# Turning the normalised fp8 pixels of two FFNs by a transposing DMA instead of TensorE

### What does this kernel compute?

```python
# --- layer 0 ---
x = x + _L0_conv_ref(_ln_c(x), ...)          # patches 3x3, scores against 512 masks, argmax, MLP
t = _to_tokens(x)
t = t + _L0_ffn_ref(_ln_t(t), W1, b1, W2, b2)
# --- layer 1 ---
x = x + _L1_conv_ref(_ln_c(x))               # x / (2 + 1e-4 * box5x5(sum x^2)) ** 0.75
t = t + _L1_ffn_ref(_ln_t(t), W1, b1, W2, b2)

def _qlinear(x, W, b):                       # q_mul: 5 exponent, 2 mantissa bits; q_acc: 5, 10
    y = q_acc(jnp.einsum('bsk,nk->bsn', q_mul(x), q_mul(W)))
    return q_acc(y + q_mul(b))
# ffn: h = relu(_qlinear(x, W1, b1)); y = _qlinear(h, W2, b2)
```

### What was edited?

The pixels of `x8` are stored as interleaved pairs: `x8[p, a, c, t]` is channel c of pixel 2a + t, so that two fp8 values make one 16-bit element. One transposing DMA per FFN and tile, issued by SyncE, turns the five blocks of 128 x 128 such elements into `xT[c, a, p]`. TensorE reads the moving operand of the hidden products from there in fp8 with a step of two bytes, in column groups of 512, 512 and 128. The transposing matmuls, their PSUM units and ScalarE's copies are gone, so an FFN has 11 units instead of 14.

```diff
-UNITS = G + HC * G + 2
+PAIRS = J // 2 + 1
+COLUMNS = [(0, 512), (512, 1024), (1024, J * P)]
+UNITS = HC * G + 2
...
-                self.x8 = sb(f"{name}_x8", [P, J, C], F8)
-                self.xT = sb(f"{name}_xT", [P, J * P], BF16)
+                self.x8 = sb(f"{name}_x8", [P, PAIRS, P, 2], F8)
+                self.xT = sb(f"{name}_xT", [P, PAIRS, P], F16)
+                self.turned = sem(f"{name}_turned")
...
+            def turn(ffn, tile):
+                sp.wait_ge(ffn.x8_ready, tile + 1)
+                hold(sp, passed["sync"])
+                wait_past(sp, ffn.filled, tile * UNITS)
+                hold(sp, passed["sync"])
+                sp.dma_start_transpose(ffn.xT[:, :, :], ffn.x8[:].rearrange("p a c t -> p (a c t)").bitcast(F16)
+                                       ).then_inc(ffn.turned, 16)
             def body(k):
+                if k.rear is not None:
+                    turn(ffn1, k.rear)
                 if k.fs is not None:
                     load_tokens(k.fs, k.p)
                     load_pixels(k.fs, k.p)
+                if k.back is not None:
+                    turn(ffn0, k.back)
                 if k.rtail is not None:
...
-                    if u < G:
-                        if u == 0:
-                            pe.wait_ge(ffn.x8_ready, tile + 1)
-                        hold(pe, passed["tensor"])
-                        for i in range(J // G):
-                            last = pe.matmul(bank[0:C, i * P:(i + 1) * P], ffn.x8[:, u * G + i, :],
-                                             ident_b[:, :], start=True, stop=True)
+                    if u < HC * G:
+                        c, g = divmod(u, G)
+                        if u == 0:
+                            pe.wait_ge(ffn.turned, (tile + 1) * 16)
+                        hold(pe, passed["tensor"])
+                        c0, c1 = COLUMNS[g]
+                        pairs = ffn.xT[:, c0 // (2 * P):(c1 + P) // (2 * P), :].bitcast(F8).rearrange(
+                            "p a (x t) -> p a t x", t=2)
+                        if g == G - 1:
+                            pairs = pairs[:, :, 0:1, :]
+                        last = pe.matmul(bank[:, 0:c1 - c0], w1q[:, ffn.layer, c * P:(c + 1) * P], pairs,
+                                         start=True, stop=True)
...
-                    if u < G:
-                        last = copy(ffn.xT[0:C, u * GW:(u + 1) * GW], bank[0:C, 0:GW])
-                    elif u < G + HC * G:
-                        c, g = divmod(u - G, G)
-                        last = copy(ffn.hid[:, c, g * GW:(g + 1) * GW], bank[:, 0:GW])
+                    if u < HC * G:
+                        c, g = divmod(u, G)
+                        c0, c1 = COLUMNS[g]
+                        last = copy(ffn.hid[:, c, c0:c1], bank[:, 0:c1 - c0])
...
-                    last = nc.scalar.activation(ffn.x8[:, j, :], x[:, j, :], ACT.Identity, bias=bias_c[:, j:j + 1],
+                    last = nc.scalar.activation(ffn.x8[:, j // 2, 0:C, j % 2], x[:, j, :], ACT.Identity, bias=bias_c[:, j:j + 1],
```

More of the change, by code:

```diff
@@ L280, in __init__ @@
                 self.p = known % 2
+                self.tail_p, self.back_p, self.rear_p = ((known + PARTS[x]) % 2 for x in ("tail", "back", "rear"))
                 self.q = 1 - self.p
@@ L379, in _, with fill @@
             pe.wait_ge(w_act, 1)
-            def fill(ffn, tile, first, units):
+            def fill(ffn, tile, tp, first, units):
                 for u in range(first, first + units):
                     pe.wait_ge(ffn.taken, tile * UNITS + u + 1)
-                    bank = banks[:, ffn.bank + u % 2, :]
-                    if u < G:
+                    bank = banks[:, ffn.bank + (tp + u) % 2, :]
+                    if u < HC * G:
+                        c, g = divmod(u, G)
                         if u == 0:
-                            pe.wait_ge(ffn.x8_ready, tile + 1)
+                            pe.wait_ge(ffn.turned, (tile + 1) * 16)
                         hold(pe, passed["tensor"])
-                        for i in range(J // G):
-                            last = pe.matmul(bank[0:C, i * P:(i + 1) * P], ffn.x8[:, u * G + i, :],
-                                             ident_b[:, :], start=True, stop=True)
-                    elif u < G + HC * G:
-                        c, g = divmod(u - G, G)
[L396 to L400, removed]
+                        c0, c1 = COLUMNS[g]
[5 more added lines that the diff above has]
+                                         start=True, stop=True)
                     else:
@@ L498, in hidden_units @@
                     if tile is not None:
-                        fill(ffn, tile, G + first, units)
+                        fill(ffn, tile, k.back_p if ffn is ffn0 else k.rear_p, first, units)
                 scores(0, 2)
                 if k.tail is not None:
-                    fill(ffn0, k.tail, G + HC * G, 2)
+                    fill(ffn0, k.tail, k.tail_p, HC * G, 2)
                 if k.f3 is not None:
                     mlp_turn(k.f3)
-                if k.rear is not None:
-                    fill(ffn1, k.rear, 0, G)
                 if k.lrn is not None:
@@ L535, in body @@
                 scores(6, 7)
-                if k.back is not None:
-                    fill(ffn0, k.back, 0, G)
                 hidden_units(ffn0, k.back, 0, 2)
@@ L546, in body @@
                 if k.rear is not None:
-                    fill(ffn1, k.rear, G + HC * G, 2)
+                    fill(ffn1, k.rear, k.rear_p, HC * G, 2)
                 window_sums(k, 10, WINDOW_PARTS)
@@ L566, in _, with take @@
             last.then_inc(w_act, 1)
-            def take(ffn, tile, first, units):
+            def take(ffn, tile, tp, first, units):
                 for u in range(first, first + units):
                     act.wait_ge(ffn.filled, tile * UNITS + u + 1)
-                    bank = banks[:, ffn.bank + u % 2, :]
-                    if u < G:
-                        last = copy(ffn.xT[0:C, u * GW:(u + 1) * GW], bank[0:C, 0:GW])
-                    elif u < G + HC * G:
-                        c, g = divmod(u - G, G)
-                        last = copy(ffn.hid[:, c, g * GW:(g + 1) * GW], bank[:, 0:GW])
+                    bank = banks[:, ffn.bank + (tp + u) % 2, :]
+                    if u < HC * G:
+                        c, g = divmod(u, G)
+                        c0, c1 = COLUMNS[g]
+                        last = copy(ffn.hid[:, c, c0:c1], bank[:, 0:c1 - c0])
                     else:
@@ L583, in take, with norm @@
                     last.then_inc(ffn.taken, 1)
-            def norm(ffn, x, scale_c, bias_c, j0=0, j1=J):
+            def norm(ffn, tile, x, scale_c, bias_c, j0=0, j1=J):
+                if j0 == 0:
+                    wait_past(act, ffn.turned, tile * 16)
                 hold(act, passed["scalar"])
                 for j in range(j0, j1):
-                    last = nc.scalar.activation(ffn.x8[:, j, :], x[:, j, :], ACT.Identity, bias=bias_c[:, j:j + 1],
+                    last = nc.scalar.activation(ffn.x8[:, j // 2, 0:C, j % 2], x[:, j, :], ACT.Identity, bias=bias_c[:, j:j + 1],
                                                 scale=scale_c[:, j:j + 1], saturate=False)
@@ L616, in norm1 @@
                     act.wait_ge(x3_rest_ready, k.pre + 1)
-                norm(ffn1, x3[:, k.pre3], cols[k.q][:, 2, :], cols[k.q][:, 3, :], j0, j1)
+                norm(ffn1, k.pre, x3[:, k.pre3], cols[k.q][:, 2, :], cols[k.q][:, 3, :], j0, j1)
             def body(k):
@@ L621, in take_hidden @@
                     if tile is not None:
-                        take(ffn, tile, G + first, units)
+                        take(ffn, tile, k.back_p if ffn is ffn0 else k.rear_p, first, units)
                 if k.tail is not None:
-                    take(ffn0, k.tail, G + HC * G, 2)
+                    take(ffn0, k.tail, k.tail_p, HC * G, 2)
                 lrn_pixels(k, 0, 1)
@@ L629, in body @@
                     copy(inpT[:, :], ps_a[0:D1, 0:P]).then_inc(inpT_ready, 1)
-                if k.rear is not None:
-                    take(ffn1, k.rear, 0, G)
                 lrn_pixels(k, 1, 2)
@@ L661, in body @@
                     act.wait_ge(x1_ready, k.back + 1)
-                    norm(ffn0, x1[k.p], roots[k.p][:, 0, :], nb1)
+                    norm(ffn0, k.back, x1[k.p], roots[k.p][:, 0, :], nb1)
                 norm1(k, 0, 3)
-                if k.back is not None:
-                    take(ffn0, k.back, 0, G)
                 for u in range(0, 4, 2):
@@ L670, in body @@
                 if k.rear is not None:
-                    take(ffn1, k.rear, G + HC * G, 2)
+                    take(ffn1, k.rear, k.rear_p, HC * G, 2)
                 norm1(k, 5, J)
@@ L691, in _ @@
             nc.vector.memset(wc[:], 0.0)
-            for operand in (*xc, wcT, winT, w1q, ffn0.xT, ffn1.xT):
+            for ffn in (ffn0, ffn1):
```

(4 more changed lines are left out.)

### Where does the old version spend its time?

The page is one execution under the profiler, slowest core; times in us unless marked ns, Lnnn a source line. Parts: engine busy times, 40 slices in busy tenths (PEclk is TensorE's granted clock), DMA queues, the critical chain, the costliest instruction groups (busy, mean ns, idle before and its releaser), DMA issues. The chain is left out here.

```text
span 3777.3 us, 82608 instructions
## 1 busy us (share of the span) xinstructions
PE 3088.5 (82%) x17928; PEld 1696.7 (45%) x17928; DVE 3090.0 (82%) x11127; ACT 2897.7 (77%) x7558; POOL 2554.5 (68%) x3993
## 2 busy tenths in 40 slices
PE   5888888888888888888888888888888788888755
PEld 2444444444444444444444444444444444444432
DVE  6888989888888888888898888989888888888731
ACT  0444888877787887778788787888878787788877
POOL 2555777766777677677777776776777667777753
PEclk9999999999999999999999999999999999999855
DMA  2111111111111111112111111111111111111000
GB/s 81 45 44 37 55 56 58 60 49 54 54 56 53 58 55 58 50 48 63 50 54 58 49 59 53 55 59 49 55 58 53 50 58 54 54 54 54 23 29 33
DMA packets 64737, 197.81 MB, mean 52 GB/s; under 512 B 11391, under 2 KB 14632, under 8 KB 64168
## 3 DMA queue, kind: packets, MB, share of 16 engines
q1 hardware_dynamic: 53928, 172.76, 14.3%
q0 software_dynamic: 10240, 18.89, 2.0%
HBM read 134.60 MB, written 57.02 MB: 51 GB/s over the span
## 5 line engine op out<-in xcount | busy, mean ns | idle before, releaser
L422 PE MATMUL banks<-wcT,xc 128*128 128x512 f32 x2304 | 1264.9, 653 | 141.6 <-DVE mx L772 98.3
L556 ACT ACTIVATE ffn_hid<-banks 128x384 f16<-128x384 f32 x2304 | 1026.9, 487 | 313.5 <-PE banks L399 289.4
L772 DVE TENSOR_REDUCE mx<-banks 128x1 f32<-128x512 f32 x1152 | 771.9, 684 | 248.7 <-PE banks L422 239.5
L399 PE MATMUL banks<-ffn_xT,w1q 128*128 128x384 bf16 x2304 | 684.8, 351 | 182.8 <-ACT ffn_hid L556 137.4
L1044 POOL TENSOR_TENSOR ffn_f<-ffn_y,b2q 128x864 f16<-128x864 f16 x256 | 469.3, 1833 | 412.8 <-DVE nb L757 331.8
L422 PEld LDWEIGHTS banks<-wcT,xc 128*128 128x128 f32 x2304 | 431.7, 206 | 388.1 <-issue 193.5
L399 PEld LDWEIGHTS banks<-ffn_xT,w1q 128*128 128x128 bf16 x2304 | 230.6, 100 | 803.7 <-ACT ffn_hid L556 589.1
L1047 POOL TENSOR_TENSOR x<-x,ffn_f 128x864 f32<-128x864 f32 (+1 forms) x256 | 472.9, 1847 | 66.3 <-POOL ffn_f L1044 66.3
L863 DVE TENSOR_SCALAR ffn_hid<-ffn_hid,b1q 128x1152 f16<-128x1152 f16 x768 | 413.7, 550 | 122.4 <-ACT ffn_hid L556 122.4
L590 ACT ACTIVATE ffn_x<-x,cols 128x96 fp8e5<-128x96 f32 x1152 | 461.3, 456 | 0.0
L556 ACT ACTIVATE ffn_y<-banks 128x480 f16<-128x480 f32 (+1 forms) x512 | 256.8, 531 | 228.6 <-PE banks L407 226.8
(11 more groups left out here) (147 smaller groups left out, 4453.3 us busy)
## 6 DMA issues: line engine op xcount, KB each, us to landing
xt<-x_tok_in SPq DMA_DIRECT2D x128, 432.0 KB, 3.2
xc<-x_chan_in SPq DMA_DIRECT2D x128, 432.0 KB, 3.7
out_tok<-x SPq DMA_DIRECT2D x128, 432.0 KB
win<-x_tok_in,xrow POOLq DMA_INDIRECT x128, 2.6
wrow<-vector_table,vidx POOLq DMA_INDIRECT x128, 2.7
shift<-shift_in SPq DMA_DIRECT2D x1, 960.0 KB, 5.2
vector_table<-wtab SPq DMA_DIRECT2D x1, 384.0 KB, 2.9
w1raw<-w_in SPq DMA_DIRECT2D x1, 288.0 KB, 5.6
```

The source lines that it names most:

```text
L399: last = pe.matmul(bank[:, 0:GW], w1q[:, ffn.layer, c * P:(c + 1) * P], ffn.xT[:, g * GW:(g + 1) * GW], start=True, stop=True)
L422: last = pe.matmul(ps_score[score_bank(j)], xc[p][:, j, :], wcT[:, :], start=True, stop=True)
L556: return nc.scalar.activation(dst, src, ACT.Copy)
L772: nc.vector.tensor_reduce(mx[p][:, j:j + 1], ps_score[score_bank(j)], AX.X, ALU.max).then_inc(score_taken, 1)
```

### What were the times without the change?

| | before |
|---|---|
| time, median of 3 runs | 3792.33 us |
| profiled execution, its own time | 3779.17 us |
| its span | 3777.3 us |
| PE (TensorE matmul) busy | 3088.5 us, 82% |
| DVE (VectorE) busy | 3090.0 us, 82% |
| ACT (ScalarE) busy | 2897.7 us, 77% |
| POOL (GpSimd) busy | 2554.5 us, 68% |
| mean granted TensorE clock | 0.931 |
| longest wait: PEld L399 for ACT `ffn_hid` | 589.1 us |

### Faster or slower?

Slower: a run takes 3.7% more time than it did.

The kernel after took 3933.87 us (median of 10 runs, 3888.19 to 3948.41), the kernel before 3787.54 us in the same comparison: a ratio of 1.0367 (95% interval 1.0327 to 1.0408). By the medians that is 146 us slower, by the ratio 139 us: the ratio leaves out two of the ten runs, 3947.21 and 3948.41 us, which count as slow, and the medians hold all ten. The profiled execution has a span of 3925.7 us and took 3927.55 us, at a mean granted TensorE clock of 0.914.

A forecast was written before the change was run, and what follows sets the result against it. No single engine was taken to bound the kernel; chains across engines in program order pace the step. 3792 us, plus 230 for the first FFN's turn, minus 60 of saved work, gave 3960 us, range 3740 to 4230.

The forecast's parts named there:

- a late first product that holds up the score behind it in TensorE's queue: In TensorE's queue: whatever holds the first hidden product also holds the scores VectorE waits for; 1.8 us lost per step.
- ScalarE's and TensorE's busy time would not set the end: Whole kernel: ScalarE loses 345.7 us of copies, TensorE 228.5 us of transposes, but both are below 85% busy.
- a turn above 2.4 us: Between the first FFN's norm and first hidden product: a DMA turn of 2.4 us would be even.
- the estimate of its length: The transposing DMA with its wait, after the first FFN's norm: 3.5 to 5.5 us, likeliest 4.2.
- the loss of 1.8 us per step: Score after the first FFN's norm starts later: 1.8 us per step, times 128 tiles 230 us.
- The 60 us of saved work: Of the transposes and copies removed, only some 60 us credited, as VectorE and TensorE chains set the rest of the step.
- the second FFN's turn has the start of the next step to hide in: At the step's end: the second FFN's DMA turn can hide in the next step's start; no loss was priced for it.

### Why was the prediction right in its direction and range, and where its sum was not?

The main cause of the slowdown, the largest part of it that the traces separate, is the time from the end of the first FFN's norm to its first hidden product. That time is now the issue and landing of a DMA: 2.92 us in the median over the steps, against 2.00 us by TensorE and ScalarE before. Each step has nine score matmuls for VectorE to reduce, and the eighth stands in TensorE's queue right behind the first FFN's first two hidden products. It starts 3.39 us after the norm instead of 2.80 us, and VectorE's idle time before it rose from 1.09 to 1.63 us per step. The 0.54 us are 69 us over 128 tiles.

A kernel that differs from the kernel after in one wait bears this out. In it the first FFN's products do not wait for the turn and read the pixels turned for the tile before (so it computes the wrong products). The time fell from 3933.87 to 3773.02 us, and VectorE's idle time before that score from 1.63 to 0.03 us per step. That run takes away the whole wait, of which the kernel before had 1.09 us too, so its 161 us are not the price of the change; the part that the change added is the 69 us. The mechanism, a late first product that holds up the score behind it in TensorE's queue, is the one that the prediction named. The mean granted TensorE clock does not explain the loss: it was 0.931 before, 0.914 after, and 0.911 in the run without the wait, which was no slower than the kernel before.

The steps of the prediction:

- That ScalarE's and TensorE's busy time would not set the end held. ScalarE lost 329 us of work and TensorE 124, and the kernel became 146 us slower; VectorE's work was the same, and its idle time grew.
- That a turn above 2.4 us, from the norm to the first product, would lose held: it took 2.92 us. But the estimate of its length, 4.2 us (3.5 to 5.5), was too long, and with it the loss of 1.8 us per step: the score is 0.59 us later, not 1.8. As 128 tiles that is 75 us instead of 230.
- The 60 us of saved work that the prediction credited show in no run. With no wait for the first FFN's turn, the change as a whole, two FFNs' transposes and copies gone, gained 14 us (3787.21 to 3773.02). That run also has a longer wait for window pixels, so it does not measure the credit by itself.
- What the prediction did not see is the queue that the turn joins. It said that the second FFN's turn has the start of the next step to hide in. In the step read from the trace it does: it is issued at 2021.47 us, and the second FFN's first product runs at 2026.71. But SyncE issues in program order, and the turn's wait for the norm held back two loads of 432 KB (issued at 2022.97 and 2023.56 us in that step) until they met the gather of window pixels that GpSimd issues. With the second FFN alone turned by DMA the kernel took 3874.25 us (ratio 1.0254), with VectorE's wait before the eighth score as before and the gather landing in 3.7 instead of 2.6 us. With the loads put ahead of that turn in the kernel after, it took 3901.0 us, 33 us less. The intervals of these two overlap (ratios 1.0271 to 1.0355 and 1.0327 to 1.0408), but the trace shows the cause removed: VectorE's waits before the third and fourth score, which come behind the gather, went from 0.24 and 0.64 to 0.07 and 0.50 us, 0.31 us per step.

So the predicted 3960 us came near 3933.87 by luck, by errors that offset each other: a landing priced too high against a credit that no run shows and a cost on the queue that was missed. That the time fell inside the range says little, as 3740 to 4230 us held the kernel before as well. The two measured costs, 69 and about 33 us, make 102 of the 146 us. Uneven column groups (512, 512, 128) put alone into the kernel before cost 8 us (ratio 1.0021); in that run the eighth score also started 0.36 us later, and VectorE's wait before it grew by only 0.14 us, so a delay there is not always paid in full. If these parts may be added, the remaining 36 us lie in many small waits and were not separated.

The Trainium skill, on the page "DMA: Bandwidth & Descriptors", section "Anatomy of one DMA — SWDGE (gpsimd) path", gives a transfer issued by GpSimd a fixed cost of about 2.0 us plus bytes over 436 GB/s. For the 160 KB of a turn that would be an estimate of 2.4 us; the trace has 2.59 us from issue to landing, on SyncE's path instead. For a sixth block of 32 KB the same formula would add 0.08 us, and the traces have 0.18 us more (2.77 us), so it is near but not exact here. The same page of the Trainium skill, in "Issuing engines are not separate DMA queues", says that transfers issued by different engines run on the same 16 DMA engines and interleave. The traces fit that: GpSimd's gather landed in 2.6 us in the kernel before, and in 3.7 us where, with the second FFN alone turned by DMA, SyncE's turn and loads went out beside it.

### What carries over to other kernels?

When work moves from a compute engine to a DMA, price the time from the producer's last instruction to the consumer's first, at the one point where the consumer's queue also holds work for others; the busy time that is saved tells nothing until that is known. Put a DMA that waits for a late producer behind the loads in its issuing engine's program, or it moves them, and look at what else is landing then. The Trainium skill's advice in "DMA: Bandwidth & Descriptors", section "Rules for kernel authors", is to issue a DMA early, compute, and wait for it late. The times fit: with products that read the turn of the tile before, the kernel took 3773.02 us, and with products that wait for the turn just issued 3933.87. The first of these works on the wrong tile's pixels; no run here shows the products moved one step later with the right result.

### What did the runs show of the hardware that I had not expected?

With even column groups of 384 and six blocks per turn instead of five, the landing was 0.18 us longer, and the kernel with both FFNs turned by DMA came out 98 us slower, at 4032.35 us. In many steps of such kernels the granted clock fell during the score that came after TensorE's idle time. Here is one step of the kernel in which the first FFN alone is turned, in six blocks (stretch, us, busy us of PE, PEld, DVE, ACT and POOL, granted clock, DMA share, GB/s): scores ahead of the idle time, the idle time itself, and the products and score behind it.

```profile
2008.20:2010.00 1.80, 1.80 (x5) 0.54 (x3) 1.80 (x5) 1.80 (x6) 0.26 (x1) 1.00 0.22 55
2010.00:2012.20 2.20, 0.04 (x1) 0.00 (x0) 1.80 (x4) 0.24 (x1) 1.92 (x1) 1.00 0.64 140
2012.30:2014.50 2.20, 2.20 (x4) 0.78 (x5) 0.00 (x0) 1.22 (x3) 1.94 (x8) 0.57 0.89 280
```

The clock went from full to 0.57, near the lower of its two levels (1.2 and 2.4 GHz), and the score behind the landing took 2.00 us, against 1.03 us in the step shown of the kernel before:

```profile
2012.71 2.00 PE L454 MATMUL banks<-wcT,xc 128*128 128x512 f32 x2
```

The same stretch of the kernel after, five blocks, kept its full clock in the step shown; its DMA engines were also less busy there (a share of 0.57 against 0.89), and no run separates the two differences:

```profile
2012.50:2014.00 1.50, 1.50 (x5) 0.54 (x5) 0.00 (x0) 1.10 (x3) 1.42 (x5) 1.00 0.57 221
```

On the mean over the steps that score took 1.68 us with the first FFN alone and six blocks, 1.47 with both FFNs and six blocks, 1.21 in the kernel after and 1.16 before. The mean granted clock during it, over 96 steps, was 0.65, 0.76, 0.89 and 0.94, after idle times of TensorE of 2.22, 2.22, 1.92 and 0 us (medians). So behind a longer landing stand slower scores. Both may be part of the 98 us; no run parts the two, nor the sixth block from the even groups. The equal idle times of the first two, with clocks of 0.65 and 0.76, show that its length alone does not settle the clock.

The turns also multiplied the DMA packets: 64,737 in the kernel before, 236,755 after. The rise is about 672 packets for each of the 256 turns, all of it under 512 bytes (11,391 such packets before, 183,423 after).

The fp8 operand with a step of two bytes cost TensorE nothing to be seen: a product of 384 columns took 326 ns in the median with fp8 pixels (even groups, both FFNs by DMA), and 327 ns with bf16 pixels in the kernel before. Writing `x8` as interleaved bytes cost ScalarE nothing either: the median was 456 ns each, against 455.

One thing stays open: ScalarE's idle time before the first FFN's output copy rose from 1.31 to 1.69 us per step (means over 96 steps), and fell back to 1.29 where no product waited for the first FFN's turn; no run isolates it.
